# Triple gate on images: the place of TensorE's loop turn, the order of the gate sums, and three moved steps

## The edit

PE's loop over images runs from step 11 of one image to step 10 of the next, with the steps before and behind it written out. `spread` waits for its half of gates_ps first, and at a new image puts the eight column turns in ahead of the waits for weights and pixel rows, and ahead of the row matmuls. The pixel gate leaves a step sooner, and its rows for a new image come back two steps sooner. The sigmoids stand a step later in the table, behind that step's normalising and ahead of its scaling. The rest of the stacking is shared out to two later steps.

```diff
-    SPLIT_AT, SIGMOID, PICK_AT, STACK = after_turn(3), after_turn(4), after_turn(4), after_turn(6)
-    LEAVE_S, FIRST_S = after_turn(5), {t + 6 + part: part for t, part in TURN.items()}
+    SPLIT_AT, SIGMOID, PICK_AT = after_turn(3), after_turn(5), after_turn(4)
+    STACK, STACK_OLD, STACK_NEW = after_turn(6), after_turn(7), after_turn(8)
+    LEAVE_S, FIRST_S = after_turn(4), {t + (7 if part == LOW else 5): part for t, part in TURN.items()}
+    PE_BACK = 11
...
                         csum_leaves(gate_image(j, TURNED[s]), TURNED[s], fill)
+                    if goes(SIGMOID, s, fill, last):
+                        sigmoids(gate_image(j, SIGMOID[s]), SIGMOID[s], fill)
...
-                    if goes(SIGMOID, s, fill, last):
-                        sigmoids(gate_image(j, SIGMOID[s]), SIGMOID[s], fill)
-                    if goes(STACK, s, fill, last):
-                        stack_rest(gate_image(j, STACK[s]), STACK[s])
+                    if goes(STACK_OLD, s, fill, last):
+                        stack_old(STACK_OLD[s])
+                    if goes(STACK_NEW, s, fill, last):
+                        stack_new(STACK_NEW[s], slice(2, PICKS))
...
-                if r == 0 and f == 0:
-                    pe.wait_ge(h_sigmoid, j + 1)
+                if not (first and r == 0):
+                    pe.wait_ge(gated, unit(j, r, f) - 1)
+                if r == 0:
+                    if f == 0:
+                        pe.wait_ge(h_sigmoid, j + 1)
+                    for row in range(ROWS):
+                        turn(gates_ps[:, f, row * W:(row + 1) * W], gate_h[:, f * P:(f + 1) * P],
+                             start=row % QROWS == 0, stop=False)
...
-                if not (first and r == 0):
-                    pe.wait_ge(gated, unit(j, r, f) - 1)
                 rows = KROWS if r == 0 else KSAME if r % GTILES else KBOTH
                 for q in range(QUADS):
                     px = (r % GTILES) * TPX + q * QPX
-                    dst = gates_ps[:, f, q * QPX:(q + 1) * QPX]
-                    last = pe.matmul(dst, gw_stack[0:rows, g, f * P:(f + 1) * P], pix[0:rows, g % 2, px:px + QPX],
-                                     start=(r == 0), stop=(r == TILES - 1), skip_group_check=True)
-                    if r == 0:
-                        for row in range(QROWS):
-                            last = turn(dst[:, row * W:(row + 1) * W], gate_h[:, f * P:(f + 1) * P],
-                                        start=False, stop=False)
+                    last = pe.matmul(gates_ps[:, f, q * QPX:(q + 1) * QPX], gw_stack[0:rows, g, f * P:(f + 1) * P],
+                                     pix[0:rows, g % 2, px:px + QPX], start=False, stop=(r == TILES - 1),
+                                     skip_group_check=True)
...
-            steps(-1, fill=True)
-            steps(0, first=True)
-            with pe.Fori(1, N - 1) as j:
-                steps(j)
+            steps(-1, fill=True, begin=FILL)
+            steps(0, first=True, end=PE_BACK)
+            with pe.Fori(0, N - 2) as j:
+                steps(j, begin=PE_BACK)
+                steps(j + 1, end=PE_BACK)
+            steps(N - 2, begin=PE_BACK)
             steps(N - 1, last=True)
```

More of the change, by code:

```diff
@@ L82, in triple_gate_kernel @@
     FILL = UNITS - LEAD
-    assert max(SIGMOID) < UNITS - 3 and min(POOLS) > min(S_MAX) and min(EARLY) > max(SIGMOID) - UNITS
+    assert max(STACK_NEW) < UNITS and PE_BACK > max(step for step, part in PICK_AT.items() if part == LOW) and min(POOLS) > min(S_MAX) and min(EARLY) > max(SIGMOID) - UNITS
     TAIL = 12
@@ L588, in stack_new, with stack_old @@
                                bias=col(ONES)[0:OLD]).then_inc(w_stacked, 1)
-            def stack_rest(m, part):
+            def stack_old(part):
                 g = part * PICKS
@@ L597, in stack_rest @@
                                ).then_inc(w_stacked, 1)
-                stack_new(part, slice(2, PICKS))
             def scale(j, r, f, first=False, last=False):
@@ L1005, in spread, with steps @@
                     px = (r % GTILES) * TPX + q * QPX
-                    dst = gates_ps[:, f, q * QPX:(q + 1) * QPX]
-                    last = pe.matmul(dst, gw_stack[0:rows, g, f * P:(f + 1) * P], pix[0:rows, g % 2, px:px + QPX],
-                                     start=(r == 0), stop=(r == TILES - 1), skip_group_check=True)
-                    if r == 0:
-                        for row in range(QROWS):
-                            last = turn(dst[:, row * W:(row + 1) * W], gate_h[:, f * P:(f + 1) * P],
-                                        start=False, stop=False)
+                    last = pe.matmul(gates_ps[:, f, q * QPX:(q + 1) * QPX], gw_stack[0:rows, g, f * P:(f + 1) * P],
+                                     pix[0:rows, g % 2, px:px + QPX], start=False, stop=(r == TILES - 1),
+                                     skip_group_check=True)
                 last.then_inc(gates_ready, 1)
             pe.wait_ge(picker, PICKERS)
-            def steps(j, fill=False, first=False, last=False):
-                for s in range(FILL if fill else 0, UNITS):
+            def steps(j, fill=False, first=False, last=False, begin=0, end=UNITS):
+                for s in range(begin, end):
                     m, k, f = pooled_unit(j, s)
```

## The program it belongs to

```python
x_norm = (x - mean) * rsqrt(var + EPS) * bn_w + bn_b        # mean, var over images and pixels
gate(z, w, b) = sigmoid(conv7x7(stack(z.max(axis=1), z.mean(axis=1)), w, b))
o1 = gate over (channel, column), pooled over the rows,    times x_norm
o2 = gate over (row, channel),    pooled over the columns, times x_norm
o3 = gate over (row, column),     pooled over the channels, times x_norm
out = x + gamma * (o1 + o2 + o3) / 3
```

## The kernel as it stood

| | |
|---|---|
| median of 3 runs | 2752.09 us |
| the profiled execution's own time, its span | 2750.43 us, 2748.7 us |
| DVE busy | 2614.1 us, 95% |
| POOL (GpSimd) busy | 2186.1 us, 80% |
| ACT busy | 2016.3 us, 73% |
| PE busy | 1909.1 us, 69% |
| mean granted clock of PE | 0.718 |
| DVE idle before L794, whole span | 76.6 us, of which 36.9 us ended by PE gates_ps L828 |
| DMA share, GB/s from 1500 to 2600 us | 0.90, 301 |

### One profiled run, no edit

The page is one execution under the profiler, slowest core; times in us unless marked ns, Lnnn a source line. Parts: engine busy times, 40 slices in busy tenths (PEclk is TensorE's granted clock), DMA queues, the critical chain, the costliest instruction groups (busy, mean ns, idle before and its releaser), DMA issues.

```text
span 2748.7 us, 55718 instructions
## 1 busy us (share of the span) xinstructions
PE 1909.1 (69%) x18900; PEld 1266.6 (46%) x18900; DVE 2614.1 (95%) x1887; ACT 2016.3 (73%) x2495; POOL 2186.1 (80%) x1207
## 2 busy tenths in 40 slices
PE   4665466456645777778777787777767777777774
PEld 4665466456645544434444444433434444444431
DVE  7999999999998999999999999999999999999997
ACT  5788778878877577777777777777777777777774
POOL 8999999999997576776767767677676776767767
PEclk8788778778876677766767667676776667766665
DMA  9999989989991089898988999898898998988985
GB/s 336 410 373 333 317 301 330 331 305 312 333 322 44 16 302 302 298 304 304 307 297 298 306 304 309 289 303 296 306 303 296 306 302 299 314 292 298 307 284 213
DMA packets 250052, 811.11 MB, mean 295 GB/s; under 512 B 47866, under 2 KB 53284, under 8 KB 249892
## 3 DMA queue, kind: packets, MB, share of 16 engines
q1 hardware_dynamic: 246488, 802.33, 84.4%
q10 hardware_dynamic: 3404, 6.30, 0.6%
HBM read 532.19 MB, written 276.34 MB: 294 GB/s over the span
## 4 chain that ended last, share of the span: by engine, by line
POOL 44%; issue 29%; DVE 13%; PE 9%; ACT 2%; POOLq 1%; DMA 1%; DVEq 0%; ACTq 0%; SPq 0%
POOL image L468 23%; POOL scaled L428 15%; DVE scaled L794 5%; PE conv_ps L899 4%; POOL cmax_b L432 3%; DVE cmax_b L777 3%; DVE wmax L767 2%; PE csum_ps L890 1%; DVE normed L712 1%; PE gates_ps L1007 1%; PE turn_ps L828 1%; DVE gates_ps L692 1%; POOL z_h L444 1%; PE csum_ps L828 1%; POOL gate_ws L459 1%
## 5 line engine op out<-in xcount | busy, mean ns | idle before, releaser
L468 POOL TENSOR_TENSOR image<-image,scaled 128x1024 f32<-128x1024 f32 x499 | 1177.4, 2362 | 453.4 <-DVE scaled L794 453.2
L613 ACT ACTIVATE scaled<-image,small 128x1024 f32<-128x1024 f32 x502 | 622.4, 1240 | 378.9 <-POOL image L468 378.6
L794 DVE TENSOR_TENSOR scaled<-gates_ps,scaled 128x1024 f32<-128x1024 f32 x502 | 603.3, 1202 | 76.6 <-PE gates_ps L828 36.9
L559 ACT ACTIVATE normed<-image,small 128x1024 f32<-128x1024 f32 x512 | 628.9, 1231 | 25.9 <-DVE cmax_b L777 15.3
L518 ACT ACTIVATE normed<-image,small 128x1024 f32<-128x1024 f32 x512 | 589.2, 1151 | 77.5 <-issue 16.6
L428 POOL TENSOR_TENSOR scaled<-image 128x1024 f32<-128x1024 f32 x256 | 604.2, 2371 | 8.1 <-DVE wmax L705 4.3
L692 DVE SCALAR_TENSOR_TENSOR gates_ps<-image,small,gates_ps 128x1024 f32<-128x1024 f32 x480 | 592.8, 1280 | 0.0
L777 DVE TRANSPOSE_TENSOR_REDUCE cmax_b<-normed 128x64 f32<-128x2048 f32 x256 | 588.8, 2300 | 0.0
L767 DVE TENSOR_REDUCE wmax<-normed 128x16 f32<-128x2048 f32 x256 | 580.1, 2266 | 5.4 <-ACT normed L559 5.3
L890 PE MATMUL csum_ps<-normed,mean_strip 128*32 128x128 f32 x8192 | 445.3, 353 | 125.4 <-ACT normed L559 100.7
L1007 PE MATMUL gates_ps<-pix,gw_stack 54*128 54x512 bf16 (+2 forms) x1024 | 429.4, 505 | 119.0 <-DVE scaled L794 91.5
(11 more groups left out here) (100 smaller groups left out, 1315.2 us busy)
## 6 DMA issues: line engine op xcount, KB each, us to landing
image<-in_x SPq DMA_DIRECT2D x256, 1024.0 KB, 7.5
out<-image SPq DMA_DIRECT2D x512, 512.0 KB, 4.2
image<-in_x SPq DMA_DIRECT2D x480, 512.0 KB, 5.0
kept_pools<-pools ACTq DMA_DIRECT2D x16, 384.0 KB, 2.3
pools<-kept_pools SPq DMA_DIRECT2D x16, 384.0 KB, 4.6
pix<-via_s SPq DMA_DIRECT2D x240, 12.0 KB
bands<-via_lines SPq DMA_DIRECT2D x1, 2688.0 KB, 12.8
via_s<-ws_parts SPq DMA_DIRECT2D x64, 24.0 KB, 4.0
```

The source lines that it names most:

```text
L468: pool.tensor_tensor(image[:, r, f, :], image[:, r, f, :], scaled_unit(s, last), ALU.add).then_inc(added, 1)
L559: act.activation(normed[:, k % 2, f, :], image[:, k, f, :], ACT.Identity, scale=col(A, f), bias=col(D, f)).then_inc(normed_ready, 1)
L613: act.activation(scaled_unit(s, last), image[:, r, f, :], ACT.Identity, scale=col(A3, f), bias=col(D3, f)).then_inc(scaled_ready, 1)
L794: dve.tensor_tensor(unit_px, gates_ps[:, f, :], unit_px, ALU.mult).then_inc(gated, 1)
```

## Measured

About level: a run takes 0.23% more time than it did.

The kernel takes 2755.31 us, the median of 20 runs (2747.03 to 2766.05), against 2748.64 us before in as many runs (2741.77 to 2754.89): the ratio is 1.0023, with a 95% interval from 1.0013 to 1.0034. The profiled execution took 2762.43 us, with a span of 2760.6 us. The change made the kernel slower by 0.23%, where 1.3% faster was forecast (2715 us against the 2752.09 us that were known then).

What follows compares the result with a forecast made beforehand. The prediction took DVE as the limit in the second sweep, busy 95% over the whole span. It summed 2752 - 34 + 3 - 6 = 2715 us, 8 times in 10 between 2704 and 2733.

Steps and rivals of the forecast that it cites:

- The boundary (34 us off): At image boundaries in the second sweep, DVE's 36.9 us of idle time on L828's column turns ends; 34 us taken off.
- Sigmoids and stacking (6 us off): Sigmoids behind a normalising let ACT use its wait for the convolution: 0.4 us per image, 6 us over fifteen.
- The turn behind step 10 just fits, 3 us in all: PE's loop turn behind step 10: step 12's gates stand at about 1906.9, DVE takes them at 1907.47; 3 us added.
- The way to slower, about 2762 us: Turn at step 10 costs DVE 3.3 us in 15 images, no relief from rows: about 2762 us; chance of slower 0.04.

## Review

### Why the prediction was wrong

The forecast was 2715 us and 0.91 for faster; measured were 2755.31 us and 0.23% slower than before. Its steps, one by one:

- **The boundary (34 us off): right.** It said that the loop's turn taken away and the column turns ahead of the pixel rows' wait would clear the boundary's wait, 36.9 us in the trace before. In the trace after, none of DVE's waits for gates stands at a boundary. With the turn left at the boundary and ScalarE's old order, so that only the order in the gate sums and the sooner sends were new, the kernel took 2716.42 us, 31.5 us less than before; moving the turn behind step 10 with a well placed head gave 8.8 us on top of the other parts (2708.65 to 2699.84 us).
- **Sigmoids and stacking (6 us off): right, the size rough.** Undone alone, with the turn at the boundary, they cost 7.8 us (2708.65 to 2716.42 us).
- **The turn behind step 10 just fits, 3 us in all: wrong, and this is the step that failed.** It took one stop of 3.25 us from a boundary, the longest of 13 there (1.4 to 3.3 us), and carried it to step 10 as if one stop were a property of any turn. There the turn makes two stops, 2.94 and 3.73 us in the image shown, and from the start of the last fill ahead of them to the end of the next one it takes 10.15 us (1675.85 to 1686.00) where about 5.9 had been reckoned (1900.99 to 1906.9). DVE waits 4.03 us in that image and up to 6.1 in others, 61.0 us behind the 13 jumps together, against the 3 us of the sum.
- **The way to slower, about 2762 us: near the measured time, in part by luck.** It named the turn as the danger, which was so, but with a stop of 3.3 us in 15 images and a boundary without relief from the rows. The figure comes out only with the boundary's 34 us taken off all the same (2752 - 34 + 49.5 - 6 = 2761.5). Measured were 4.7 us in the mean at 13 jumps and a boundary that did get its relief; the cost was a second stop, which the forecast left out.

The main cause of the measured outcome is the place of the loop's first instruction. In the changed kernel it stands three instructions ahead of the end of a block in which instructions are fetched. After each of 13 jumps back TensorE gets the block of the head, runs one matmul, and stands still till the next block is there. With seven instructions that do nothing ahead of the loop, and nothing else changed, the second stop is gone, DVE's waits for gates fall from 63.6 to 8.7 us, and the kernel takes 2699.84 us, 1.7% faster than before (ratio 0.9829) instead of 0.23% slower. The reverse holds too: with the head of the old loop moved 113 instructions, to 39 ahead of a block's end, a second stop appears and the kernel before becomes slower by 33 us (2779.74 us), some 3.5 of them from the added instructions themselves, once.

Put end to end, the steps from the kernel before to the changed one are -31.5, -7.8 and -8.8 us, and +55.5 for the second stop (2699.84 to 2755.31). They are differences between successive kernels, so that their sum of 7.4 us is near the measured 6.7 confirms no step; it only says that the sets of runs agree.

Without the second stop the change gives more than was forecast: 2699.84 us lies below the range of 2704 to 2733. DVE's waits for gates go from 45.1 us (36.9 on the column turns and 8.2 on the row matmuls) to 8.7 us, which is 36.4 where 34 less 3 had been reckoned, and its waits for ACT's scaling from 31.0 to 20.5 us, 10.5 where 6 had been.

The size of a block is told by three places of the second stop, with TensorE's instructions counted as the trace has them (an fp32 matmul that isn't a transpose is four of them, two weight loads and two matmuls). In the changed kernel it stands 3 instructions behind the head, with the head of that loop moved by 179 instructions it stands 80 behind, and with the old loop's head moved by 113 it stands 39 behind: all three agree with a step of 256 instructions. A packet of the instruction queue has 16.4 KB, and between two jumps of a body of 1909 instructions come nine packets before and ten after; a step of half that size would want about twice as many. The Trainium skill, in "Runtime: NRT & Kernel Launch", section "Instruction fetch mechanics", says that the buffer is refilled in blocks of 16 KiB, 256 instructions each, and that a taken branch to a target outside the two pages that it holds must fetch the target's page before going on. The trace agrees on both: packets of 16.4 KB, and a stop of 2.94 us at the jump. The same section says that crossing a block's end is mostly hidden. That holds in straight code here: in the kernel before, all 12 stops of TensorE with "issue" as their cause stand at jumps, though several block ends lie between two of them. It doesn't hold right behind a jump: there it cost 3.1 to 4.8 us when one matmul lay between, 0.6 to 3.0 us with 39 instructions between, and up to 2.3 us with 80.

Could it have been read before? Not from the rows that were used: the old loop's head lies 152 instructions ahead of a block's end by this count, and shows one stop. The count alone wouldn't have told it either, as it gives the distance between the old head and the new one but not where the blocks end. What could be had is that the body fits into eight blocks in one place and needs nine in another, which the queue shows as 144 and 157 packets over 13 jumps.

### What to carry to other kernels

When a loop's head moves, or anything ahead of it, its distance to the end of the fetch block changes by chance, and a change worth 1.7% measured as a small loss here. Look behind the jump for a second stop that cuts a run of matmuls in two (x1, then x15) with "issue" as its cause and for more packets on the instruction queue; if they are there, move the head by a few idle instructions before judging the change. Such padding isn't free when it is long: with 172 more instructions of waits (179 instead of seven) the second sweep started 13.5 us later. The cost isn't in proportion: with 113 of them ahead of the old loop it started some 3.5 us later.

### What the runs showed of the hardware

- Behind a jump back, in a loop of 1909 instructions, TensorE's matmuls stood still for 1.4 to 3.3 us in the kernel before and 1.7 to 3.8 us in the changed one, over 13 jumps each; the longest in any run was 4.7 us.
- The first sweep's loop, 525 instructions, jumps back too, and between its jumps the instruction queue moved no packet (none from 110 to 890 us of the changed kernel); in the loop of 1909 it moved nine or ten each time.
- The block behind that of the head wasn't there when TensorE went on. From the first matmul behind the jump to the first one behind the second stop it took 3.5 to 5.2 us with the block's end 3 instructions behind the head, and 2.9 to 5.2 us with 39. Work between the two takes from the second stop: its mean was 4.1 us with 3 instructions and 1.5 us with 39, and with 80 it was missing at 6 of 13 jumps.
- An fp32 matmul that isn't a transpose ran as two matmuls with two weight loads, transposes of fp32 and bf16 matmuls as one each.
